# Projecting the columns that feed both a and b once, as three fp32r products of high and low parts

**Profiler page.** One profiled execution on the slowest core, in us unless ns is written; L12 is line 12 of the kernel. 1 busy time (PEld: TensorE's weight loads), 2 busy tenths in 40 slices (PEclk: granted clock), 3 DMA queues, 4 the chain that ended last, 5 costly groups with the idle time before them and its releaser, 6 DMA issues.

```text
span 835.5 us, 14288 instructions; the slowest of 8 cores (819.1 to 835.5 us)
## 1 busy us (share of the span) xinstructions
PE 781.7 (94%) x5760; PEld 741.0 (89%) x5760; DVE 484.1 (58%) x1456; ACT 182.5 (22%) x394; POOL 142.6 (17%) x66
## 2 busy tenths in 40 slices
PE   4998999998999999999999999998869999999993
PEld 4998999998999998999989999888868788888882
DVE  0665676674767755776766641001000688888887
ACT  0000000000000000000000001000011499999996
POOL 0000000000000000000000000000000088888885
PEclk9899999999999999999999999999998999999997
DMA  7999999589999699997899999999997145555423
GB/s 178 310 282 295 320 314 316 184 241 288 317 321 333 204 243 309 313 314 248 237 292 314 290 285 348 340 342 340 339 339 297 51 153 202 200 191 190 178 102 152
DMA packets 84114, 219.56 MB, mean 263 GB/s; under 512 B 4816, under 2 KB 54992, under 8 KB 75984
## 3 DMA queue, kind: packets, MB, share of 16 engines
q1 hardware_dynamic: 82608, 218.12, 80.6%
q10 hardware_dynamic: 1440, 0.53, 0.4%
HBM read 151.52 MB, written 67.11 MB: 262 GB/s over the span
## 4 chain that ended last, share of the span: by engine, by line
PE 56%; DMA 22%; ACT 16%; issue 3%; DVE 2%; ACTq 0%; DVEq 0%
PE banks L406 34%; PE banks L146 13%; DMA ring<-ab_scratch 12%; ACT o_t L554 10%; PE banks L449 6%; DMA x_piece<-in_x_cols 5%; ACT x_t L540 5%; DMA ab_scratch<-stage 3%; DMA bias_ab<-in_L_conv_ba 2%; ACT gate L537 1%; DMA w_ab<-in_L_conv_Wb 1%; PE banks L435 1%; PE banks L489 1%; DVE resident L579 0%; DVE o_t L763 0%
## 5 line engine op out<-in xcount | busy, mean ns | idle before, releaser
L406 PE MATMUL banks<-w_ab,x_piece 128*128 128x128 f32 x3072 | 374.7, 281 | 21.1 <-DMA x_piece<-in_x_cols 6.9
L406 PEld LDWEIGHTS banks<-w_ab,x_piece 128*128 128x128 f32 x3072 | 364.3, 198 | 23.1 <-DMA x_piece<-in_x_cols 10.9
L579 DVE TENSOR_TENSOR resident<-banks,bias_ab 128x512 f32<-128x512 f32 x192 | 132.2, 688 | 172.4 <-DMA ab_scratch<-stage 76.8
L782 POOL TENSOR_TENSOR o_t<-o_t,gamma_b 128x1024 f32<-128x1024 f32 x30 | 71.0, 2365 | 682.0 <-ACT o_t L554 682.0
L449 PE MATMUL banks<-ring 128*128 128x256 f32 x512 | 134.1, 418 | 15.7 <-DMA ring<-ab_scratch 15.7
L449 PEld LDWEIGHTS banks<-ring 128*128 128x128 f32 x512 | 126.1, 335 | 23.7 <-DMA ring<-ab_scratch 21.7
L146 PE MATMUL banks<-resident 128*128 128x128 f32 x1024 | 132.5, 276 | 0.7 <-DVE stage L579 0.5
L146 PEld LDWEIGHTS banks<-resident 128*128 128x128 f32 x1024 | 123.3, 192 | 1.8 <-DVE stage L579 0.7
L525 ACT ACT_TABLE_LOAD x1 | 1.3, 1283 | 512.3 <-PE banks L449 512.3
L554 ACT ACTIVATE o_t<-banks,shift,scale 128x128 f32<-128x128 f32 x256 | 95.5, 459 | 1.3 <-DVE shift L704 1.2
L579 DVE TENSOR_TENSOR stage<-banks,bias_ab 128x512 f32<-128x512 f32 x128 | 86.9, 679 | 0.0
(11 more groups left out here) (28 smaller groups left out, 299.7 us busy)
## 6 DMA issues: line engine op xcount, KB each, us to landing
x_piece<-in_x_cols SPq DMA_DIRECT2D x160, 512.0 KB, 11.2
ab_scratch<-stage SPq DMA_DIRECT2D x48, 1024.0 KB, 11.7
ring<-ab_scratch SPq DMA_DIRECT2D x32, 1536.0 KB, 18.9
x_t<-in_x_tokens SPq DMA_DIRECT2D x16, 1024.0 KB, 5.9
out_dram<-o_t SPq DMA_DIRECT2D x15, 1024.0 KB, 3.9
out_dram<-o_t SPq DMA_DIRECT2D x4, 256.0 KB, 2.3
w_ab<-in_L_conv_Wb ACTq DMA_DIRECT2D x1, 64.0 KB, 5.9
bias_ab<-in_L_conv_bb ACTq DMA_DIRECT2D x1, 64.0 KB, 9.9
```

What stands on the lines that cost most here:

```text
L406: last = nc.tensor.matmul(c.ps_ab[:, step % PSUM_SLOTS, i, :], c.x_piece[:, (piece + 1) % X_SLOTS, i, :], c.w_ab[:, P:2 * P] if is_b else ...
L579: return nc.vector.tensor_tensor(out, products_of, bias, ALU.add)
L782: nc.gpsimd.tensor_tensor(tiles, tiles, by_row(c.gamma_b, rows), ALU.mult).then_inc(scaled, 1)
```

**Timings so far.**

| quantity | value |
|---|---|
| time, median of 3 runs (lowest to highest) | 838.86 us (832.94 to 848.48) |
| time of the profiled execution | 837.41 us |
| its span, slowest of 8 cores (fastest) | 835.5 us (819.1) |
| PE busy, share of the span | 781.7 us, 94% |
| weight loads (PEld) busy | 741.0 us, 89% |
| DVE busy | 484.1 us, 58% |
| ACT and POOL busy | 182.5 us and 142.6 us |
| DMA, mean rate over the span | 263 GB/s, 219.56 MB |
| mean granted TensorE clock, median of the cores of die 0 / die 1 | 0.981 / 0.984 |

**Reference program.**

```python
# x: 512 x 512 x 128; all weights 128 x 128; everything in float32
a = x @ Wa + ba
b = x @ Wb + bb
g = sigmoid(x @ Wg + bg)
update = einsum('bjic,bjkc->bikc', a, b)     # for every channel c a 512x512x512 product
update = (g * update) @ Wo + bo
y = x + update
out = (y - mean(y)) / sqrt(var(y) + 1e-5) * gamma + beta
```

**Patch.** Blocks 0 and 1 are no longer projected twice, by Wa in one job and by Wb in another. Four jobs of 16 columns take them, each step four columns, and one product gives a and b side by side (256 output columns). These products are in fp32r: x and the two weights are split into a high part, as fp32r holds it, and a low part, the remainder, and the sum is high·high + high·low + low·high. ScalarE makes the high parts of x (three slots), GpSimd the low parts, in place in the x slots. The other eight jobs of a tile stay in float32. The stores of the new jobs are two DMAs with runs of half the length. VectorE has three operations in a new step instead of two. The resident channels have eleven places, not twelve, the resident products at the end of a tile run beside two jobs instead of four, and the arena and the first loads of the ring are laid out anew.

```diff
-JOBS = [(4, True, 2), (5, True, 3), (0, True, 0), (0, False, 0), (1, True, 1), (1, False, 1), (2, False, 2), (3, False, 3),
-        (6, True, 4), (7, True, 5), (8, True, 6), (9, True, 7)]
-X_ORDER = [4, 5, 0, 1, 2, 3, 6, 7, 8, 9]
+JOBS = [(4, ONLY_B, 2, 0), (5, ONLY_B, 3, 0), (6, ONLY_B, 4, 0), (0, BOTH, 0, 0), (0, BOTH, 0, 1), (1, BOTH, 1, 0),
+        (1, BOTH, 1, 1), (2, ONLY_A, 2, 0), (3, ONLY_A, 3, 0), (7, ONLY_B, 5, 0), (8, ONLY_B, 6, 0), (9, ONLY_B, 7, 0)]
+X_ORDER = [4, 5, 6, 0, 1, 2, 3, 7, 8, 9]
 STEP_COLS = 8
+BOTH_COLS = STEP_COLS // 2
 SECOND_HALF_STEPS = range(0, 3 * JOB_STEPS)
-FIRST_HALF_STEPS = range(8 * JOB_STEPS, 12 * JOB_STEPS)
+FIRST_HALF_STEPS = range(9 * JOB_STEPS, 11 * JOB_STEPS)
...
         # SyncE, store_block(n), a job of both kinds
+                run = slice(half * HALF_RUN, (half + 1) * HALF_RUN)
+                parts = c.stage[:, n % STAGES].rearrange("p c i -> p (c i)").rearrange(
+                    "p (k g f) -> p k g f", k=2, g=GROUPS)
+                sp.dma_start(ab_scratch[:, tile, :, place_of(False, ab_block), run].rearrange("g p f -> p g f"),
+                             parts[:, 0]).then_inc(stored[n % STAGES], 16)
+                sp.dma_start(ab_scratch[:, tile, :, place_of(True, ab_block), run].rearrange("g p f -> p g f"),
+                             parts[:, 1]).then_inc(stored[n % STAGES], 16)
...
         # TensorE
+            def product_pair(acc, slot, column, both, first):
+
+                high = c.x_high[:, both % HIGH_SLOTS, column % BOTH_COLS, :]
+                low = c.x_low[:, slot, column, :]
+                nc.tensor.matmul(acc, high, c.w_high[:, :], start=first, stop=False, skip_group_check=True)
+                nc.tensor.matmul(acc, high, c.w_low[:, :], start=False, stop=False, skip_group_check=True)
+                return nc.tensor.matmul(acc, low, c.w_high[:, :], start=False, stop=True, skip_group_check=True)
...
+                    if kind == BOTH:
+                        if both == 0:
+                            pe.wait_ge(w_lows, 1)
+                        pe.wait_ge(x_lows, both + 1)
...
+                    if kind == BOTH:
+                        for i in range(BOTH_COLS):
+                            acc = c.ps_ab[:, step % PSUM_SLOTS, 2 * i:2 * i + 2, :].rearrange("p k c -> p (k c)")
+                            last = product_pair(acc, slot, first_column + i, both, i % 2 == 0)
+                        both += 1
...
         # ScalarE
+            nc.scalar.activation(c.w_high[:, :], c.w_ab[:, :], ACT.Copy).then_inc(w_highs, 1)
+            for m, (n, s) in enumerate(both_steps):
+                piece, column = piece_and_columns(n, s)
+                act.wait_ge(piece_in[slot_of(piece)], 16 * (piece // X_SLOTS + 1))
+                if m >= HIGH_SLOTS:
+
+                    before, t = both_steps[m - HIGH_SLOTS]
+                    act.wait_ge(projected, before * JOB_STEPS + t + 1)
+                nc.scalar.activation(c.x_high[:, m % HIGH_SLOTS], c.x_piece[:, slot_of(piece), column:column + BOTH_COLS, :],
+                                     ACT.Copy).then_inc(x_highs, 1)
...
         # VectorE, a step of both kinds (512, 256 and 256 elements of a partition)
+                        nc.vector.tensor_tensor(c.resident[:, :, a_place:b_place + 1:b_place - a_place, columns],
+                                                products_of[:, :, :, 0:RESIDENT].rearrange("p k i c -> p c k i"),
+                                                bias, ALU.add)
+                        values = SPILLED * HALF_BLOCK
+                        spilled_a(stage[:, 0:values], in_half, products_of[:, 0, :, RESIDENT:P])
+                        spilled_b(stage[:, values:2 * values].rearrange("p (g c i) -> p g c i", g=GROUPS, c=GROUP)[:, :, :, in_half],
+                                  products_of[:, 1, :, RESIDENT:P]).then_inc(evacuated, 1)
...
         # GpSimd
+            for m, (n, s) in enumerate(both_steps):
+                piece, column = piece_and_columns(n, s)
+                columns = slice(column, column + BOTH_COLS)
+                pool.wait_ge(x_highs, m + 1)
+                nc.gpsimd.tensor_tensor(c.x_low[:, slot_of(piece), columns, :], c.x_piece[:, slot_of(piece), columns, :],
+                                        c.x_high[:, m % HIGH_SLOTS].bitcast(F32), ALU.subtract).then_inc(x_lows, 1)
```

More of the change, by code:

```diff
@@ L39 @@
 SPILLED = P - RESIDENT
-PLACES = AB_BLOCKS
+PLACES = AB_BLOCKS - 1
 GROUP = 8
@@ L55 @@
 X_SLOTS = 7
+HIGH_SLOTS = 3
 STAGES = 2
@@ L75 @@
 REST_BYTES = 79872
[L77 to L85, removed]
-JOBS = [(4, True, 2), (5, True, 3), (0, True, 0), (0, False, 0), (1, True, 1), (1, False, 1), (2, False, 2), (3, False, 3),
-        (6, True, 4), (7, True, 5), (8, True, 6), (9, True, 7)]
-X_ORDER = [4, 5, 0, 1, 2, 3, 6, 7, 8, 9]
+X_PIECE_AT = 24576
+HIGH_AT = X_PIECE_AT + X_SLOTS * PIECE * P * 4
+STAGE_AT = HIGH_AT + HIGH_SLOTS * (PIECE // 2) * P * 4
+WEIGHTS_AT = 75776
+CONSTS_AT = 77824
+RING_AT = [24576, 36864, 49152, 0, 12288]
+X_T_AT = [61440, 69632, 49152, 0]
+O_T_AT = [16384, 24576, 32768, 40960]
+GATED_AT = [8192, 10240, 12288]
+STATS_AT = 14336
+GATE_AT = [57344, 59392]
+ONLY_A, ONLY_B, BOTH = range(3)
+JOBS = [(4, ONLY_B, 2, 0), (5, ONLY_B, 3, 0), (6, ONLY_B, 4, 0), (0, BOTH, 0, 0), (0, BOTH, 0, 1), (1, BOTH, 1, 0),
+        (1, BOTH, 1, 1), (2, ONLY_A, 2, 0), (3, ONLY_A, 3, 0), (7, ONLY_B, 5, 0), (8, ONLY_B, 6, 0), (9, ONLY_B, 7, 0)]
+X_ORDER = [4, 5, 6, 0, 1, 2, 3, 7, 8, 9]
 STEP_COLS = 8
+BOTH_COLS = STEP_COLS // 2
 JOB_STEPS = BLOCK // STEP_COLS
@@ L119 @@
     QUADS = RESIDENT // QUAD
-    LAST_FIRST = 10
+    LAST_FIRST = 11
     TAIL = QUADS - LAST_FIRST
@@ L143, in multiply @@
         rows = self.rows[:, channel]
-        b_first = A_BLOCKS + half * B_HALF
+        b_first = A_BLOCKS + half * (B_HALF - 1)
         acc = self.ps[:, quad % self.BANKS, m, :].rearrange("p (b i) -> p b i", i=BLOCK)
@@ L216, in build, with piece_and_columns, slot_of, stored_count @@
     jobs = [(tile,) + job for tile in range(ROW_TILES) for job in JOBS]
[L218 to L221, removed]
-        for s in range(JOB_STEPS):
-            final_step[first_piece[n] + s] = n * JOB_STEPS + s
+    def piece_and_columns(n, s):
+        tile, x_block, kind, _, half = jobs[n]
+        first = tile * PIECES + JOB_STEPS * X_ORDER.index(x_block)
+        if kind == BOTH:
+            return first + 2 * half + s // 2, s % 2 * BOTH_COLS
+        return first + s, 0
+    final_step = [None] * (ROW_TILES * PIECES)
+    both_steps = []
+    for n, (_, _, kind, _, _) in enumerate(jobs):
+        for s in range(JOB_STEPS):
+            final_step[piece_and_columns(n, s)[0]] = n * JOB_STEPS + s
+            if kind == BOTH:
+                both_steps.append((n, s))
+    def slot_of(piece):
+        return (piece + 1) % X_SLOTS
+    def stored_count(stage, until):
+        return sum(32 if jobs[n][2] == BOTH else 16 for n in range(stage, until, STAGES))
     def beside(step):
@@ L253, in build @@
         projected = sem("projected")
+        w_highs = sem("w_highs")
+        w_lows = sem("w_lows")
+        x_highs = sem("x_highs")
+        x_lows = sem("x_lows")
         evacuated = sem("evacuated")
@@ L282, in raw @@
             a_rows = rows[:, 0:A_BLOCKS, :, :].rearrange("p b c i -> p (b c i)").rearrange("p (i c) -> p i c", c=GROUP)
-            return a_rows[:, :, n], rows[:, A_BLOCKS:AB_BLOCKS, n, :]
+            halves = rows[:, A_BLOCKS:AB_BLOCKS, :, :].rearrange("p b c i -> p (b c i)")
+            return a_rows[:, :, n], halves.rearrange("p (h c i) -> p h c i", c=GROUP, i=HALF_BLOCK)[:, :, n, :]
         def place(step):
@@ L298, in stored_tiles @@
             for s in range(STAGES):
-                engine.wait_ge(stored[s], 16 * (tiles * len(JOBS) // STAGES))
+                engine.wait_ge(stored[s], stored_count(s, tiles * len(JOBS)))
         @block.sync
@@ L306, in load_piece @@
                     sp.wait_ge(projected, final_step[piece - X_SLOTS] + 1)
-                sp.dma_start(c.x_piece[:, (piece + 1) % X_SLOTS].rearrange("p i j -> p (i j)"),
-                             x_cols[piece]).then_inc(piece_in[(piece + 1) % X_SLOTS], 16)
+                sp.dma_start(c.x_piece[:, slot_of(piece)].rearrange("p i j -> p (i j)"),
+                             x_cols[piece]).then_inc(piece_in[slot_of(piece)], 16)
             def store_block(n):
-                tile, _, is_b, ab_block = jobs[n]
+                tile, _, kind, ab_block, half = jobs[n]
                 sp.wait_ge(evacuated, (n + 1) * JOB_STEPS)
-                sp.dma_start(ab_scratch[:, tile, :, place_of(is_b, ab_block), :].rearrange("g p f -> p g f"),
-                             c.stage[:, n % STAGES].rearrange("p (g c) i -> p g (c i)", c=GROUP)
-                             ).then_inc(stored[n % STAGES], 16)
+                if kind != BOTH:
+                    sp.dma_start(ab_scratch[:, tile, :, place_of(kind == ONLY_B, ab_block), :].rearrange("g p f -> p g f"),
```

(96 more changed lines are left out.)

37 lines of the change are left out of this document (16 added, 21 removed).

**Outcome.** Change in run time: +2.2%.

| quantity | before | after |
|---|---|---|
| time, median (lowest to highest) | 841.41 us, 8 runs (832.94 to 850.78) | 856.94 us, 8 runs (846.92 to 860.94) |
| ratio, 95% interval | | 1.0223 (1.0173 to 1.0272) |
| median span of the cores with a mean granted clock of 0.965 or more | 827 us in the profiled run, 824 us in 33 later runs | 832 us |
| end of the projection (start of the first ring product), mean of such cores in the profiled run | 479.0 us | 482.3 us |
| time of the profiled execution, span of its slowest core | 837.41, 835.5 us | 854.06, 852.2 us |

The kernel became slower by 2.2%; this ratio is taken from the fast runs alone, so it differs a little from that of the two medians (1.018).

What follows compares the result with a forecast made beforehand. The prediction took TensorE to set the pace while columns are projected, with DMA close behind. 838.9 us, less 28.7 for cheaper shared columns, plus 8 for VectorE and waits, gave 818 us, range 799 to 842 us.

Steps and rivals of the forecast that it cites:

- TensorE sets the pace, four matmuls of 0.112 us a shared column: In the column projection: TensorE is the limit, with four matmuls costing 0.448 us for each shared column before the change.
- An fp32r product of 256 columns takes one pass, about 0.112 us: Shared columns: three such products take 0.336 us, 0.112 us less; over 256 columns 28.7 us off TensorE's path.
- The way to the slower side that the forecast called the strongest: Shared columns: products of 0.246 us make a column 0.74 us, kernel about 913 us; slower by over 2% had chance 0.15.
- VectorE's three operations and GpSimd's subtraction just keep up: In a new step: TensorE 1.34 us, VectorE 1.5 us less some overlap, GpSimd 1.2 us, so it just keeps up.
- A tile moves 33.5 MB, some 104 us, and lasts some 110 us, so 8 us are enough for all waits: Projection tiles: traffic stays the same; 8 us given back for VectorE and waits on stores and pieces, about 2 us a tile.
- The resident products keep their work: Resident products, with the ring and the last part: work unchanged, with no term in the sum.
- The milder way to no change, that DMA is already the limit and halved store runs slow it: Projection transfers: DMA already limits and halved store runs slow it, time near 840 us; within 2% had chance 0.29.

**Why the prediction was wrong.**

The forecast was 818 us, faster by 2.5%; measured was a median of 856.94 us, a ratio of 1.0223.

The main cause: the change took work from TensorE in a stretch that then ran at the pace of DMA, so the work saved came back as waiting. On the cores whose clock was not disturbed TensorE's work fell by 22.5 us, but its idle time in the projection (the first 480 us or so, in which x is multiplied by the weights) rose from 20.2 to 40.8 us, and it ran at half of its clock for 21 us instead of 10; the projection ended at 482.3 us instead of 479.0. When half of the bytes of most x loads were left out, and nothing else, the changed kernel's cores went from 832 to 805 us, while the same relief took the kernel before from 824 to 821 us only: before the change TensorE was the limit of the projection, after it DMA is.

- *TensorE sets the pace, four matmuls of 0.112 us a shared column*: right for the kernel before. With most loads halved the kernel before gained only 3 us.
- *An fp32r product of 256 columns takes one pass, about 0.112 us*: the kind was right and the size a little off. It takes 0.120 us, and the saving is 22.5 us, not 28.7. The way to the slower side that the forecast called the strongest, products of 0.246 us, did not occur.
- *VectorE's three operations and GpSimd's subtraction just keep up*: right. A step of TensorE's is 1.44 us; VectorE's three operations took 1.26 us back to back and GpSimd's 1.29 us, and waits of TensorE on GpSimd were 2.8 us in all on core 1. Where VectorE was late, it had waited for a store.
- *A tile moves 33.5 MB, some 104 us, and lasts some 110 us, so 8 us are enough for all waits*: this is the step that failed, and the 8 us are the term that was mis-sized: the waits grew by 20.6 us, and the clock at half cost some 5 us more. (The 104 us are worked out at 320 GB/s; the row has 328, and a tile of the changed kernel lasted 119 us.) The bytes were right, but they are not needed evenly. A tile is twelve jobs, and beside some of them TensorE also makes the resident products, those of the channels that stay on the chip, which need no transfers. Before, five jobs in a row ran without resident products; after, six, jobs 3 to 8, with TensorE's part of four of them shortened as well. These use 16 pieces of x (eight columns each) and make 6 stores, 8.4 + 6.3 = 14.7 MB, in 37 us of TensorE's work. That is near 400 GB/s, and, as an estimate, 300 GB/s if the seven pieces that the slots hold ahead (3.7 MB) are taken off; the same estimate for the five jobs before, at whose start only three of the slots hold pieces ahead, is 280 GB/s (10.0 MB in 36 us). The trace of the changed kernel has 258 to 298 GB/s there at a DMA share of 1.00. So the stretch lasts 44.5 us (39.4 before), where TensorE's own work is 39 us, and the first one, which loads 28 pieces before the first resident product instead of 24, ends 8.0 us later. A mean over a tile hid this.
- *The resident products keep their work*: true, and not enough. They are also what gives DMA time to catch up, and the change moved them, which the sum put at nothing. The kernel before with the resident products at a tile's end beside two jobs instead of four, as the changed kernel has them, and nothing else changed, ended its projection at 497 us instead of 479 and took 853.98 us. From there the rest of the change wins some 15 us back (497 to 482), no more. The reverse does not hold: with these products beside three jobs the changed kernel's cores stayed at 831 us, and jobs 3 to 8 still had none. The changed kernel with fewer such jobs in a row was not run.
- *The milder way to no change, that DMA is already the limit and halved store runs slow it*: the first half is near to what happened, except that DMA became the limit only with the change. The half runs are not the cause: stores in runs of 512 bytes instead of 1 KB, put into the kernel before alone, cost it nothing (837.9 against 836.95 us), and with whole runs put back the DMA queue of the changed kernel was no less busy (715 us against 691).

These points bring the kernel from faster to 0.5 to 0.9% slower on undisturbed cores. The rest of the 2.2% goes with a lower clock of some cores: in each of the eight timed runs after, two to six cores had a mean granted clock below 0.955. In the profiled one this was a granted clock of 0.81 on one die for part of the projection, and it moved the end of the projection there to 497 us, 15 us behind the other die. How it comes about stays open.

Not all of the waiting is the loads: with half of most loads the changed kernel's stretch still lasted 41.9 us, 2.8 us above TensorE's own work. How that divides between the stores and the new jobs' operations was not separated.

**What to carry to other kernels.**

Before work is taken off the busiest engine, ask of each stretch, not of the whole, what the next limit is: bytes that the stretch needs, less what is buffered ahead, over its new length, against the GB/s that the trace shows at a full DMA share. Work that needs no transfers (here the resident products) is what DMA catches up in; a change that bunches it lengthens the starved stretch, and this alone cost 18 us in the kernel before. To tell which of two engines limits, relieve the second one in both kernels: that the changed kernel gained 27 us with half of most loads says little until the kernel before is seen to gain 3 us with the same. And take idle times from all cores: core 1 alone showed a growth of 27 us, the mean of the cores 20.6 us.

**What the runs showed of the hardware that was not expected.**

In the profiled run of the changed kernel all four cores of die 1 had a granted clock of 0.81, between the two levels of 1.2 and 2.4 GHz (0.5 and 1.0), for some 158 us, from 76 to 234 us after the start, while no core of die 0 had it, with the same work in that time (from 100 to 150 us core 0 was busy 50 of 50 us at 1.00). Core 5 (us from the start, us, busy us of PE, PEld, DVE, ACT and POOL with the number of instructions, PEclk, DMA share, GB/s):

```profile
65.50:75.50 10.00, 8.75 (x79) 8.59 (x78) 5.76 (x11) 0.00 (x0) 0.00 (x0) 1.00 1.01 239
100.00:150.00 50.00, 50.00 (x377) 50.00 (x377) 29.60 (x47) 0.85 (x2) 0.15 (x1) 0.81 0.78 250
223.00:233.00 10.00, 10.00 (x78) 10.00 (x77) 6.35 (x10) 0.00 (x0) 0.00 (x0) 0.81 0.93 292
235.00:245.00 10.00, 10.00 (x92) 10.00 (x92) 7.11 (x12) 0.00 (x0) 0.00 (x0) 1.00 0.60 160
```

TensorE had been busy for 8.75 of 10 us before the clock fell (7.81 to 8.21 on the other cores of the die), and for 50 of 50 us while it was low; it rose again behind 10 us without a pause of the engine on three of the four cores (7.98 us busy on core 4). Ten microseconds without a pause hold 75 to 78 matmuls at 0.81 and 92 at 1.00. The Trainium skill's page "TensorE: Matmul & The Clock Gate", section "Seeing it yourself", tells of a current limiter that takes a die to 13/16 of the clock (0.81) under dense matmuls on several of its cores, and holds it while the load lasts. The level agrees, and so does the whole die here; that it lasts as long as the load does not, since at 234 us it rose with three cores of the die under full load. In another run of the eight a pair of cores had a low mean clock and the other pair of its die had not (0.94 on cores 2 and 3, 0.98 on 0 and 1).

A core with a mean clock under 0.955 was in 8 of 8 runs of the changed kernel, in 10 of 33 later runs of the kernel before, and in 4 of 5 of the kernel before with the resident products at a tile's end beside two jobs, which has no fp32r product at all. So the new products are not needed for it. Counted by the order of the work, 14 of 47 runs with five jobs in a row without resident products had such a core, and 24 of 29 with six, over all kernels run except the one with one product. The order seems to bring it on; no run shows how.

In the run of the changed kernel with one fp32r product in place of three, TensorE was busy 2.79 of 5 us at a granted clock of 1.00; then the clock was 0.50, 1.2 GHz, and products that follow each other every 0.120 us at 1.00 took 0.31 us. Part of the work taken off a waiting TensorE was given back in this way, as in the changed kernel itself, with 21 us at 0.50 in its projection instead of 10.
